# Initial loads of a two-layer transformer kernel in five groups on two queues, with the derived weights among the first row's early pieces

## The chip, the core and the metric

The kernel runs on one core of one Trainium2 chip. The metric is the device time of one execution in microseconds (us). The engines are TensorE (PE: matmuls, transposes), VectorE (DVE), ScalarE (ACT), GpSimd (POOL) and SyncE (SP, here only DMA issues); each works through its own instruction list in order, and semaphores tie the lists together.

## The reference

The input is 8 rows of 256 tokens with 128 channels. Two layers follow; each block's result is added to its input and layer-normalised.

```python
# attention of layer 0
c_kv = x @ W_dkv
q_i = (x @ idx_wq).reshape(B_, L_, N_IDX_HEAD, D_HEAD)
k_i = x @ idx_wk
s_i = jax.nn.relu(jnp.einsum('bthd,bsd->bths', q_i, k_i))
I = jnp.einsum('bths,h->bts', s_i, idx_w)
...
_, idx = jax.lax.top_k(I, kk)
key_c = (c_kv @ W_uk)[bi, idx].reshape(B_, L_, kk, N_HEAD, D_HEAD)
value = (c_kv @ W_uv)[bi, idx].reshape(B_, L_, kk, N_HEAD, D_HEAD)
c_q = x @ W_dq
query_c = (c_q @ W_uq).reshape(B_, L_, N_HEAD, D_HEAD)
delta = -2.0 * jnp.pi * jax.nn.sigmoid(raw_delta)
angles_q = jnp.arange(L_, dtype=jnp.float32)[:, None] * theta[None, :] + delta
query_r = _pope((c_q @ W_qr).reshape(B_, L_, N_HEAD, D_ROPE), angles_q[None, :, None, :])
...
return out @ W_out
# the whole
x = _layernorm(x + _L0_attn_ref(x, ...), axis=-1)
x = _layernorm(x + _L0_ffn_ref(x, ...), axis=-1)    # 8 experts, 2 taken, and a shared one
x = _layernorm(x + _L1_attn_ref(x, ...), axis=-1)   # global, then windowed attention, 16 heads
x = _layernorm(x + _L1_ffn_ref(x, ...), axis=-1)
```

## The kernel before

All weights are loaded once and stay on the core. Before the first row some weights are multiplied with each other: `w_uqT` with `w_ukT` (into `w_up3`), `w_dqT` with `w_up3` (into `wq3`, which projects the queries), `w_uvT` with `w_out` (into `wvo`), `kv_downT` with `kv_up` (into `wpj`). The turn tables are made from `raw_delta`: ACT takes a tanh and two sines (L1003 to L1006), DVE combines them with `turn_u` and `turn_v` (both in tile `q_far`) into `turn`, PE transposes that, and DVE copies it to `turns_t`.

Each of the 8 rows then passes through stages. "early" (e) takes in `x`, transposes it (L592), copies it to `xaT` (ACT L1037), multiplies it by the key and index weights (L625 to L629), makes the keys (`k_feat`, `k_rot`, `keysT`), projects and turns the first half of the queries (L596, L608), and picks the best 32 of the far tokens for each query on DVE (`best_eight`: L1294, L1296, L1299, for two tiles of tokens). The picked indices go to memory and come back broadcast as `hot_first`; DVE turns them into a 0/1 table (L1355), and PE gathers keys with it (L695). "tile1" does the second half of the queries; "queries" (q) computes scores, softmax and values of layer 0; "experts" (also in e) and "later" (l) do the rest. The letters f and t are matmuls whose result nobody reads (L986), which fill gaps of PE.

The order of pieces on each engine is a string of these letters, one string for each engine (`ORDER`); a piece runs up to the next `yield` of its stage. The order is fixed when the program is built: an engine that reaches a piece waits for its semaphores there, and all that is behind waits too.

At the start SP issues 24 loads one after another, all on one semaphore `loaded`; then come rows 0 and 1 of `x` and the late loads (`w1`, `w2`, `w3` and four smaller ones), which the experts of row 0 wait for. PE, ACT, DVE and POOL all begin with a wait for the whole of `loaded`:

```python
plan(cst[:], consts)
...
ALL = 16 * len(loads)
...
pe.wait_ge(loaded, ALL)
```

## Time and profile before

| | us |
|---|---|
| median of 3 runs | 1048.74 |
| lowest and highest | 1047.98, 1056.74 |
| the profiled execution: device time | 1054.05 |
| the profiled execution: span, first to last instruction | 1052.3 |
| PE, DVE, ACT busy in it | 987.8, 753.2, 569.3 |

The profile is of a single execution. The page gives each engine's busy time and a row of 40 digits (the busy share in tenths for each fortieth of the span, 26.3 us). A row of the timeline or of the chain of waits gives the start and the duration; "x8" is the number of instructions merged into the row; what stands in brackets is how long the engine stood idle before it, and what released it. One float32 matmul appears as two PE instructions. The granted clock is given as a share of 2.4 GHz: 1.00 is 2.4 GHz, 0.50 is 1.2 GHz.

### The profile page before, as it was taken

How to read it: one execution, taken by the hardware profiler on the slowest of the kernel's cores; microseconds unless marked ns; L12 is line 12 of the kernel's file. 1: busy time of each engine (PE TensorE's matmuls, PEld its weight loads, DVE VectorE, ACT ScalarE, POOL GpSimd, SP SyncE). 2: the span in 40 equal slices, each digit the busy share in tenths (PEclk: the TensorE clock that was granted, in tenths of full speed). 3: DMA queues.
4: the chain of work that ended last, by engine and by line, in shares of the span. 5: the costliest groups of instructions: out<-in, count | busy, mean ns of one | idle time of the engine just before them, and what ended most of it. 6: DMA issues, size and time to landing. Idle time of an engine off the chain costs nothing.

```text
span 1052.3 us, 20934 instructions
## 1 busy us (share of the span) xinstructions
PE 987.8 (94%) x7521; PEld 642.0 (61%) x7521; DVE 753.2 (72%) x2756; ACT 569.3 (54%) x1452; POOL 87.8 (8%) x132
## 2 busy tenths in 40 slices
PE   2869989999999999999999999999999999999996
PEld 1536667656665667656765666566765676566553
DVE  2375766779678886988688967887688866485443
ACT  1436433867457654767266745765466724652541
POOL 0111010101011100110010101110011000000000
PEclk9979989999999999999999999999999998999998
DMA  7020110002000200020000200020002000000000
GB/s 213 1 76 2 50 32 2 1 17 66 2 6 17 67 1 2 7 82 2 1 7 17 66 1 7 16 67 1 2 7 76 2 2 6 2 1 2 6 1 6
DMA packets 12509, 24.65 MB, mean 23 GB/s; under 512 B 4413, under 2 KB 9118, under 8 KB 10870
## 3 DMA queue, kind: packets, MB, share of 16 engines
q1 hardware_dynamic: 12406, 23.31, 7.4%
q8 instruction: 60, 0.98, 0.4%
q14 instruction: 43, 0.35, 0.1%
HBM read 22.12 MB, written 1.18 MB: 22 GB/s over the span
## 4 chain that ended last, share of the span: by engine, by line
PE 64%; DVE 23%; issue 6%; ACT 5%; SPq 1%; DVEq 0%; POOL 0%; DMA 0%; POOLq 0%; ACTq 0%
PE ps L695 6%; PE ps L817 6%; PE ps L797 5%; PE ps L986 5%; PE ps L798 4%; PE ps L707 3%; PE ps L909 3%; PE ps L744 3%; PE ps L898 3%; PE ps L730 3%; PE ps L713 2%; PE ps L891 2%; PE ps L747 2%; PE ps L608 2%; DVE q_terms L446 1%
## 5 line engine op out<-in xcount | busy, mean ns | idle before, releaser
L986 PE MATMUL ps<-hide,ident_b 128*128 128x303 bf16 x1241 | 187.2, 295 | 2.7 <-DVE neg_top L1387 2.7
L986 PEld LDWEIGHTS ps<-hide,ident_b 128*128 128x128 bf16 x1241 | 116.5, 98 | 54.4 <-issue 10.3
L1180 ACT ACTIVATE pr<-ps 128x512 f32<-128x512 f32 x160 | 86.8, 594 | 33.6 <-PE ps L898 31.8
L1084 ACT ACTIVATE probs<-sc,neg_top 128x208 f32<-128x208 f32 (+1 forms) x128 | 56.7, 443 | 82.0 <-DVE neg_top L1387 81.5
L522 POOL TENSOR_TENSOR rstd<-var_e,cst 128x2 f32<-128x2 f32 x32 | 22.4, 699 | 745.6 <-DVE var_e L1272 745.6
L1094 ACT ACTIVATE probsT<-ps 128x384 f32<-128x384 f32 x96 | 47.0, 490 | 64.5 <-PE ps L730 64.4
L1387 DVE CUSTOM_DVE_ANT_0 sc<-ps,cst 128x208 f32<-128x208 f32 (+1 forms) x128 | 44.0, 344 | 44.9 <-PE ps L713 35.9
L797 PE MATMUL ps<-xfT,w 128*128 128x256 f32 x224 | 72.7, 407 | 0.3 <-DVE hid L1444 0.3
L1130 ACT ACTIVATE th<-ps 128x256 f32<-128x256 f32 x112 | 42.3, 383 | 49.9 <-PE ps L798 48.3
L798 PE MATMUL ps<-xfT,w 128*128 128x256 f32 x224 | 67.7, 384 | 0.0
L1377 DVE TENSOR_TENSOR got<-ps,rank_turn 96x512 f32<-96x512 f32 x96 | 65.3, 680 | 2.2 <-PE ps L695 2.1
L1443 DVE SCALAR_TENSOR_TENSOR th<-th,ps 128x256 f32<-128x256 f32 x112 | 46.9, 419 | 25.6 <-ACT th L1130 24.5
L817 PE MATMUL ps<-w,hid 128*128 128x128 f32 x448 | 63.2, 286 | 0.0
L817 PEld LDWEIGHTS ps<-w,hid 128*128 128x128 f32 x448 | 53.8, 191 | 8.7 <-issue 6.9
L707 PE MATMUL ps<-keysT,q_near 64*128 64x80 f32 (+1 forms) x256 | 58.1, 307 | 0.0
L744 PE MATMUL ps<-probsT,lat_win 80*32 80x128 f32 (+1 forms) x256 | 52.2, 286 | 2.3 <-ACT probsT L1094 2.0
L695 PE MATMUL ps<-hot_low,k_split 128*96 128x512 bf16 x192 | 54.2, 392 | 0.0
L797 PEld LDWEIGHTS ps<-xfT,w 128*128 128x128 f32 x224 | 39.4, 192 | 17.7 <-DVE hid L1444 8.0
L1444 DVE SCALAR_TENSOR_TENSOR hid<-th,ps 128x256 f32<-128x256 f32 x112 | 47.1, 420 | 3.8
L707 PEld LDWEIGHTS ps<-keysT,q_near 64*128 64x128 f32 x256 | 38.3, 187 | 16.3 <-issue 8.4
L798 PEld LDWEIGHTS ps<-xfT,w 128*128 128x128 f32 x224 | 43.4, 194 | 6.2
L1396 DVE TENSOR_SCALAR probs<-probs,inv_total 128x208 f32<-128x208 f32 (+1 forms) x128 | 43.7, 342 | 4.5
(268 smaller groups left out, 2033.1 us busy)
## 6 DMA issues: line engine op xcount, KB each, us to landing
hot_low<-idx_dram SPq DMA_DIRECT2D x8, 1024.0 KB, 4.8
hot_high<-idx_dram SPq DMA_DIRECT2D x8, 512.0 KB, 7.0
hot_first<-idx_dram SPq DMA_DIRECT2D x8, 384.0 KB, 3.2
w<-in_w SPq DMA_DIRECT2D x3, 896.0 KB
xa<-in_x SPq DMA_DIRECT2D x8, 128.0 KB, 6.6
out<-fin SPq DMA_DIRECT2D x8, 128.0 KB, 1.8
cst<-in_consts SPq DMA_DIRECT2D x1, 570.0 KB
wpj<-in_wpj SPq DMA_DIRECT2D x1, 352.0 KB
```

What stands on the lines that cost most here:

```text
L695: last = nc.tensor.matmul(ps[0:FE, GATH, :], k_split[0:rows, r % 2, k, kt, :], hot[0:rows, col:col + UQ * NR], start=(i == 0), stop=(i == ...
L707: last = nc.tensor.matmul(ps[:, SCO, 0:n], q_near[:, u, :], keysT[:, r % 2, ws(u):ws(u) + n], start=True, stop=True)
L744: last = nc.tensor.matmul(o, lat_win[0:n, r % 2, w, :], pt[0:n, 0, :], start=True, stop=(u < UF), skip_group_check=True)
L797: nc.tensor.matmul(bank[:, 0:S], w1[:, k, :], xfT[:], start=True, stop=True)
L798: nc.tensor.matmul(bank[:, S:2 * S], w2[:, k, :], xfT[:], start=True, stop=True).then_inc(up_ps.sem, 1)
L817: last = nc.tensor.matmul(ps[:, B0, t * D:(t + 1) * D], hid[:, b, t * P:(t + 1) * P], w3[:, b, :], start=(b == NGB and t == 0), stop=(b == ...
L986: nc.tensor.matmul(ps[:, bank, free:free + 3 * n], ident_b[:], hide[:, 0, None, 0:n].broadcast_to([P, 3, n]), start=True, stop=True)
L1084: nc.scalar.activation(probs[:, u % 2, 0:n], sc[:, u % 2, 0:n], ACT.Exp, bias=neg_top[:, u % 2:u % 2 + 1], scale=-1.0, accum_out=total[:, ...
L1094: nc.scalar.activation(probsT[:, u % 2].rearrange("p k n -> p (k n)"), ps[:, TRN, 0:3 * P], ACT.Copy).then_inc(pt_ok.sem, 1)
L1180: nc.scalar.activation(pr[:, i % PRS, :], ps[:, C0 + i % 2, :], ACT.Exp, scale=SCALE1)\
L1377: V.tensor_tensor(got[:, u % 2].rearrange("f k (q n) -> f (k q) n", n=NR), ps[0:FE, GATH, :].rearrange("f (q n) -> f q n", n=NR), rank_tur ...
L1444: V.scalar_tensor_tensor(hid[:, k, :], th[:, k % 2], 0.5, bank[:, S:2 * S], ALU.mult, ALU.mult).then_inc(hid_ok.sem, 1)
```

## The change

- The loads become five groups with a semaphore each. SP issues `loaded_up` (`w_uqT`, `w_ukT`), then row 0 of `x`, the two turn tables, `loaded_wq` (`w_up3`, `w_dqT`), and only then the rest (`loaded`), row 1 and the late loads. ACT's own queue issues `raw_delta` and the group `loaded_key` (the first 384 columns of the constants, `w_key`, `idx_wk`, `idx_wq`). For that the two masks move to the front of the constants. `raw_delta` and `idx_wk` are laid out ready on the host: 1 load each for 4 and 2 before.
- The waits for everything at the head of PE, ACT, DVE and POOL go. DVE's memsets wait for nothing.
- The derived weights are made in pieces of row 0: the product for `w_up3` ahead of the transposes of `x`; the turn table and `wq3` behind the key and index products; `wvo`'s and `wpj`'s products behind the first query projection on PE, and their copies on DVE between the last `best_eight` and the table of `hot_first`.
- 62 filler matmuls at the head of PE's order go. The rest of PE's order and all of the other engines' are as they were.

```diff
+    cols["causal"] = (p[None] >= p[:, None]) * 1.0
+    diff = p[None] - p[:, None]
+    cols["local"] = ((diff >= 0) & (diff < WIN1)) * 1.0
...
-        plan(cst[:], consts)
-        plan(turn_u, w["turns"][0])
-        plan(turn_v, w["turns"][1])
-        plan(owner, w["owner"])
-        plan(w_dqT[:], w["w_dqT"])
...
-        for k in range(4):
-            plan(raw_delta[16 * k:16 * k + 16, :], w["raw_delta"].rearrange("(n a) -> n a", a=1))
...
+        FIRST = 3 * P
+        up_loads = [(w_uqT, w["w_uqT"]), (w_ukT, w["w_ukT"])]
+        key_loads = [(cst[:, 0:FIRST], consts[:, 0:FIRST]), (w_key[:], w["w_key"]), (idx_wk[:], w["idx_wk"]),
+                     (idx_wq[:], w["idx_wq"])]
+        turn_loads = [(raw_delta[:], w["raw_delta"]), (turn_u, w["turns"][0]), (turn_v, w["turns"][1])]
+        wq_loads = [(w_up3, w["w_up3"]), (w_dqT[:], w["w_dqT"])]
+        loads = [(w_uvT, w["w_uvT"]), (w_out, w["w_out"]), (kv_downT[:], w["kv_downT"]), (kv_up[:], w["kv_up"]),
+                 (cst[:, FIRST:], consts[:, FIRST:]),
+                 (idx_w[:], w["idx_w"].rearrange("(a n) -> a n", a=1).broadcast_to([P, NI])), (owner, w["owner"]),
+                 (wg[:], w["wg"]), (norm_w[:], w["norm_w"]), (wpj[:], w["wpj"])]
...
+        MASKS, TURN, QUERY, REST = 1, 2, 3, 4
...
-            for dst, src in loads:
-                sp.dma_start(dst, src).then_inc(loaded, 16)
...
+            for dst, src in up_loads:
+                sp.dma_start(dst, src).then_inc(loaded_up, 16)
             load_row(0)
+            for dst, src in turn_loads[1:]:
+                sp.dma_start(dst, src).then_inc(loaded_turn, 16)
+            for dst, src in wq_loads:
+                sp.dma_start(dst, src).then_inc(loaded_wq, 16)
+            for dst, src in loads:
+                sp.dma_start(dst, src).then_inc(loaded, 16)
             load_row(1)
             for dst, src in late_loads:
...
-            pool.wait_ge(loaded, ALL)
...
-            pe.wait_ge(loaded, ALL)
...
-            pe.wait_ge(derived_dve, 1)
-            nc.tensor.matmul(ps[:, 5, :], w_dqT[:], w_up3.rearrange("q h f -> q (h f)"), start=True, stop=True)
...
-            pe.wait_ge(derived_dve, 2)
+            def derive_up():
+                pe.wait_ge(loaded_up, 16 * len(up_loads))
+                for h in range(H0):
+                    last = nc.tensor.matmul(ps[0:CQ, GATH, h * LAT:(h + 1) * LAT], w_uqT[:, h, :], w_ukT[:, h, :],
+                                            start=True, stop=True)
+                last.then_inc(derived_pe, 1)
+
+            def derive_queries():
+                pe.wait_ge(derived_dve, TURN)
+                pe.wait_ge(loaded_wq, 16 * len(wq_loads))
+                for t in range(2 * NT):
+                    last = nc.tensor.transpose(ps[:, TRN, t * 2 * ROPE:(t + 1) * 2 * ROPE], turn[:, t * P:(t + 1) * P],
+                                               ident[0:2 * ROPE, 0:2 * ROPE])
+                nc.tensor.matmul(ps[:, GATH, :], w_dqT[:], w_up3.rearrange("q h f -> q (h f)"), start=True,
+                                 stop=True).then_inc(derived_pe, 1)
+
+            def derive_rest():
+                pe.wait_ge(loaded, ALL)
+                for h in range(H0):
+                    last = nc.tensor.matmul(ps[0:LAT, C0 + h // 4, (h % 4) * D:(h % 4 + 1) * D], w_uvT[:, h, :],
+                                            w_out[:, h, :], start=True, stop=True)
+                last = nc.tensor.matmul(ps[:, C2, 0:3 * KV * HD], kv_downT[:], kv_up[:], start=True, stop=True)
+                last.then_inc(derived_pe, 1)
...
             def early_stage(r):
+                if r == 0:
+                    derive_up()
+                    pe.wait_ge(loaded_key, 16 * len(key_loads))
                 pe.wait_ge(x_ok[r % 2], 16 * (r // 2 + 1))
...
                 tiles_T(B0, xa[:, r % 2]).then_inc(xaT_ps.sem, 1)
+                if r == 0:
+                    pe.wait_ge(derived_dve, MASKS)
                 yield
 
                 pe.wait_ge(xaT_ok.sem, xaT_ok.at(r))
...
                 nc.tensor.matmul(ps[:, B1, 0:S], idx_wq[:, P:2 * P], xaT[:], start=True,
                                  stop=True).then_inc(idx_ps.sem, 1)
+                if r == 0:
+                    derive_queries()
...
+                if r == 0:
+                    pe.wait_ge(derived_dve, QUERY)
                 project_queries(r, 0)
+                if r == 0:
+                    derive_rest()
...
+                if r == 0:
+                    pe.wait_ge(derived_dve, REST)
                 for t in range(NT):
...
-            act.wait_ge(loaded, ALL)
-
+            act.dma_start(*turn_loads[0]).then_inc(loaded_turn, 16)
+            for dst, src in key_loads:
+                act.dma_start(dst, src).then_inc(loaded_key, 16)
+
+            act.wait_ge(loaded_turn, 16 * len(turn_loads))
             nc.scalar.activation(dlt[:, 0:1], raw_delta[:], ACT.Tanh, scale=0.5).then_inc(derived_act, 1)
             act.wait_ge(derived_act, 1)
...
-            dve.wait_ge(loaded, ALL)
...
+            def derive_masks():
+                dve.wait_ge(loaded_key, 16 * len(key_loads))
+                V.tensor_copy(ident_b[:], ident)
+                for a, name in enumerate(("causal", "local")):
+                    last = V.tensor_scalar(hide[:, a, :], c(name), 30000.0, -30000.0, ALU.mult, ALU.add)
+                last.then_inc(derived_dve, 1)
+
+            def derive_turn():
+                dve.wait_ge(loaded_turn, 16 * len(turn_loads))
+                dve.wait_ge(derived_act, 2)
+                V.tensor_tensor(dlt[:, 3:4], dlt[:, 2:3], dlt[:, 2:3], ALU.mult).then_inc(ready, 1)
+                dve.wait_ge(ready, 2)
+                V.tensor_scalar(dlt[:, 4:5], dlt[:, 3:4], 2.0, -1.0, ALU.mult, ALU.add).then_inc(ready, 1)
+                dve.wait_ge(ready, 3)
+                V.tensor_scalar(turn[:], turn_v, dlt[:, 1:2], None, ALU.mult).then_inc(ready, 1)
+                dve.wait_ge(ready, 4)
+                V.scalar_tensor_tensor(turn[:], turn_u, dlt[:, 4:5], turn[:], ALU.mult, ALU.add).then_inc(ready, 1)
+                dve.wait_ge(ready, 5)
+                V.tensor_copy(rank_turn[0:2 * ROPE, :], turn[:, 2 * S:2 * S + NR])
+                dve.wait_ge(loaded_wq, 16 * len(wq_loads))
+                dve.wait_ge(derived_pe, 1)
+                V.tensor_copy(w_up3[:, :, ROPE:FN],
+                              ps[0:CQ, GATH, 0:H0 * LAT].rearrange("q (h l) -> q h l", h=H0)).then_inc(derived_dve, 1)
+
+            def derive_queries():
+                dve.wait_ge(derived_pe, 2)
+                V.tensor_copy(turns_t[:].rearrange("p k t f -> p (k t f)"), ps[:, TRN, 0:2 * NT * 2 * ROPE])
+                V.tensor_copy(wq3[:].rearrange("d h f -> d (h f)"), ps[:, GATH, :]).then_inc(derived_dve, 1)
+                dve.wait_ge(derived_dve, QUERY)
+
+            def derive_rest():
+                dve.wait_ge(loaded, ALL)
+                V.tensor_copy(owner_b[:], owner)
+                dve.wait_ge(derived_pe, 3)
+                for h in range(4):
+                    V.tensor_copy(wvo[h * LAT:(h + 1) * LAT], ps[0:LAT, C0:C0 + 2, h * D:(h + 1) * D])
+                kk = KV * HD
+                V.tensor_copy(wpj[:, 0, H1 * HD:NQK], ps[:, C2, 0:kk])
+                V.tensor_copy(wpj[:, 0, NQK + H1 * HD:2 * NQK], ps[:, C2, kk:2 * kk])
+                V.tensor_copy(wpj[:, 0, 2 * NQK:NPJ], ps[:, C2, 2 * kk:3 * kk]).then_inc(ready, 1)
+                dve.wait_ge(ready, 6)
+                for a in range(2):
+                    last = V.tensor_scalar(wpj[:, a, :], wpj[:, a, :], norm_w[:, a:a + 1], None, ALU.mult)
+                last.then_inc(derived_dve, 1)
...
             def early_stage(r):
+                if r == 0:
+                    derive_masks()
+                    derive_turn()
...
                 V.tensor_copy(idxT[:, 2, :], ps[:, B1, 0:S]).then_inc(idx2_ok.sem, 1)
+                if r == 0:
+                    derive_queries()
...
+                if r == 0:
+                    dve.wait_ge(loaded, ALL)
                 rank_sum(r, 0, J0)
...
+                if r == 0:
+                    derive_rest()
                 dve.wait_ge(ir_ok.sem, ir_ok.at(r, 16))
...
-        "effefffffffffffffffffffffffffffefffffeefffffffffffffffffffffffffffffffffffffffffeffffeeqttteffffffff"
...
+        "eeefffffeeffffffffeffffeeqtttefffffffffffeqqqtttteffffffffffqqqtttttttffffffffqqqqqqqqqeqqqeeqeqeqqq"
...
-        "idx_wq": g["L0_attn_idx_wq"], "idx_wk": g["L0_attn_idx_wk"], "idx_w": g["L0_attn_idx_w"],
-        "raw_delta": g["L0_attn_raw_delta"], "wg": g["L0_ffn_Wg"],
+        "idx_wq": g["L0_attn_idx_wq"], "idx_wk": np.tile(g["L0_attn_idx_wk"], (1, 2)), "idx_w": g["L0_attn_idx_w"],
+        "raw_delta": np.tile(g["L0_attn_raw_delta"], 4)[:, None], "wg": g["L0_ffn_Wg"],
```

PE from the first instruction, in the kernel before (`q_near`, `q_far` host the weights that are multiplied; bank `ps` is the destination):

```order
L570 MATMUL ps<-q_near 64x32 x8
L574 MATMUL ps<-q_near 32x128 x8
L577 MATMUL ps<-kv_up,kv_downT 128x96
L580 MATMUL ps<-q_far,w_dqT 128x512
L582 MATMUL ps<-cst,turn 128x64 x4
L592 MATMUL ps<-cst,xa 128x128 x2
L986 MATMUL ps<-hide,ident_b 128x303 x2
L625 MATMUL ps<-w_key,xaT 128x96 x2
```

The same place in the changed kernel, where L563 is L570 of before, L589 is L592, L571 is L582 and L573 is L580:

```order
L563 MATMUL ps<-q_near 64x32 x8
L589 MATMUL ps<-cst,xa 128x128 x2
L627 MATMUL ps<-w_key,xaT 128x96 x2
L629 MATMUL ps<-xaT,idx_wk 128x256
L630 MATMUL ps<-xaT,idx_wq 128x256
L631 MATMUL ps<-xaT,idx_wq 128x256
L571 MATMUL ps<-cst,turn 128x64 x4
L573 MATMUL ps<-q_far,w_dqT 128x512
L640 MATMUL ps<-cst,k_rot 64x128 x2
```

Of the products of weights only the first still stands ahead of row 0's transposes; the turn transposes and the one with `w_dqT` are behind the key products, and the fillers are gone. PE at the first projection of queries, before (L596 the projection, L608 the transposes of the turned queries):

```order
L645 MATMUL ps<-cst,keysT 80x32 x12
L596 MATMUL ps<-wq,xaT 128x512
L986 MATMUL ps<-hide,ident_b 128x303 x41
L608 MATMUL ps<-cst,q_near_t 64x128 x8
L986 MATMUL ps<-hide,ident_b 128x303 x4
```

and changed (L593 is L596, L605 is L608, L996 is L986):

```order
L649 MATMUL ps<-cst,keysT 80x32 x12
L593 MATMUL ps<-wq,xaT 128x512
L579 MATMUL ps<-q_near 32x128 x8
L581 MATMUL ps<-kv_up,kv_downT 128x96
L996 MATMUL ps<-hide,ident_b 128x303 x8
L605 MATMUL ps<-cst,q_near_t 64x128 x8
```

33 of the 41 fillers have made way for the products for `wvo` and `wpj`. DVE at the table of `hot_first` in row 0, before (L1296 and L1301 end the last `best_eight`):

```order
L1296 MAX_INDEX idx_u<-top,rank_in 128x8
L1301 CAST idx_b<-idx_u 128x32
L1355 TENSOR_SCALAR hot_first<-hot_first,cst 96x2048
L1308 TENSOR_SCALAR q_low<-ps 128x256
L1377 TENSOR_TENSOR got<-ps,rank_turn 96x512
```

and changed:

```order
L1329 CAST idx_b<-idx_u 128x32
L1268 CAST owner_b<-hid 24x1408
L1271 COPY wvo<-ps 32x256 x4
L1273 COPY wpj<-ps 128x32
L1274 COPY wpj<-ps 128x32
L1275 COPY wpj<-ps 128x32
L1278 TENSOR_SCALAR wpj<-wpj,norm_w 128x352 x2
L1392 TENSOR_SCALAR hot_first<-hot_first,cst 96x2048
```

Ten instructions have come from DVE's head to between the last index and the table.

## Rows read from the trace of the kernel before

**Rows 1.** The page: the span, and PE in 40 slices.

```profile
span 1052.3 us, 20934 instructions
PE   2869989999999999999999999999999999999996
```

**Rows 2.** Timeline of SP's queue: start, duration of the issue, destination and source.

```profile
1.19 1.18 SPq L474 DMA_DIRECT2D q_far<-in_turns  x2
4.21 0.60 SPq L474 DMA_DIRECT2D q_near<-in_w_ukT  x1
6.76 0.59 SPq L474 DMA_DIRECT2D w_key<-in_w_key  x1
9.29 1.82 SPq L474 DMA_DIRECT2D raw_delta<-in_raw_delta  x4
13.50 0.94 SPq L477 DMA_DIRECT2D xa<-in_x  x2
```

**Rows 3.** Windows: stretch, length, five engines' busy us; last: clock, DMA share, GB/s.

```profile
1.00:4.00 3.00, 0.00 (x0) 0.00 (x0) 0.00 (x0) 1.02 (x1) 0.00 (x0) 1.00 0.73 233
4.00:10.00 6.00, 0.00 (x0) 0.00 (x0) 0.00 (x0) 0.00 (x0) 0.00 (x0) 1.00 1.00 198
10.00:13.00 3.00, 0.00 (x0) 0.00 (x0) 0.00 (x0) 0.00 (x0) 0.00 (x0) 1.00 0.16 18
13.00:15.40 2.40, 0.00 (x0) 0.00 (x0) 0.00 (x0) 0.00 (x0) 0.00 (x0) 1.00 0.70 200
```

**Rows 4.** Chain of waits, from the last load to the turn transposes.

```profile
13.03 2.37 DMA kv_up<-in_kv_up
...
17.36 3.55 PE ps L574 x16
20.90 0.68 PE ps L577 x2
...
26.63 2.07 PE ps L580 x2
28.70 0.44 PE ps L582 x4
```

**Rows 5.** Timeline of ACT and DVE in the same stretch.

```profile
15.42 0.20 ACT L1003 ACTIVATE dlt<-raw_delta 64x1 f32<-64x1 f32 x1 [13.40 <-DMA kv_up<-in_kv_up]
17.00 0.87 DVE L1220 CAST owner_b<-hid 24x1408 bf16<-24x1408 f32 x1
17.05 0.19 ACT L1006 ACTIVATE dlt<-dlt 64x1 f32<-64x1 f32 x1
21.95 1.69 DVE L1230 COPY wvo<-ps 32x256 f32<-32x256 f32 x4
24.07 0.72 DVE L1237 TENSOR_SCALAR wpj<-wpj,norm_w 128x352 f32<-128x352 f32 x2
24.70 0.14 DVE L1239 TENSOR_TENSOR dlt<-dlt 64x1 f32<-64x1 f32 x1
29.16 0.69 DVE L1249 COPY wq<-ps 128x512 f32<-128x512 f32 x1 [2.59 <-PE ps L582]
```

**Rows 6.** Timeline of row 0: the keys, the first queries.

```profile
30.96 0.39 ACT L1037 ACTIVATE xaT<-ps 128x256 f32<-128x256 f32 x1 [13.73 <-PE ps L592]
31.40 1.17 PE L625 MATMUL ps<-w_key,xaT 128*128 128x96 f32 x4
34.73 0.60 ACT L1041 ACTIVATE idxT<-ps 128x512 f32<-128x512 f32 x1 [3.39 <-PE ps L629]
38.61 0.29 DVE L1326 TENSOR_TENSOR k_feat<-k_log,ps 128x128 f32<-128x128 f32 x1 [3.04 <-ACT k_log L1048]
42.30 5.49 PE L986 MATMUL ps<-hide,ident_b 128*128 128x303 bf16 x41
48.83 1.03 PE L608 MATMUL ps<-cst,q_near_t 128*64 128x128 f32 x8 [1.03 <-issue]
```

**Rows 7.** Timeline of row 0: the table of picked tokens, the gather, a transpose group.

```profile
69.94 0.18 DVE L1301 CAST idx_b<-idx_u 128x32 bf16<-128x32 uint32 x1
70.03 0.74 DVE L1355 TENSOR_SCALAR hot_first<-hot_first,cst 96x2048 bf16<-96x2048 bf16 x1
70.92 1.48 PE L695 MATMUL ps<-hot_first,k_split 96*96 96x512 bf16 x3 [8.15 <-DVE hot_first L1355]
76.68 1.89 PE L608 MATMUL ps<-cst,q_near_t 128*64 128x128 f32 x8
```

**Rows 8.** Windows around that gather, columns as in group 3.

```profile
65.00:70.00 5.00, 0.00 (x0) 0.00 (x0) 3.88 (x17) 0.00 (x0) 0.00 (x0) 0.50 0.07 25
```

117 lines of the change are left out of this document (30 added, 87 removed).

## Prediction

> **What bounds the kernel now.** I read the page first: the span is 1052.3 us, and PE's digits stand at 9 in nearly every slice; 2, 8 and 6 are the first three [rows 1]. The kernel runs at the pace of a fixed order on PE from row 1 on; only the head leaves PE idle. So the worth of this change is the worth of an earlier row 0, and I read the head: SP's queue, the DMA windows, the chain of waits and the timeline, in that order.
>
> SP's queue shows issues of 0.6 us for tiles of 64 partitions and for `w_key`, and of 0.43 to 0.47 for the others, one behind another [rows 2]. The windows show what the DMA engines did meanwhile: full at 198 GB/s from 4 to 10 us, but only 0.16 busy from 10 to 13 us, where SP spends its time on tiny loads, four of them for `raw_delta` (1.82 us) [rows 2, 3]. The last load is issued at 13.03 and is there at 15.40, and only then does any engine begin [rows 4]. Next come about 15 us of derived weights in one chain: PE's products, DVE's copies, the turn table, `wq3` [rows 4, 5]. ACT copies the transposed `x` at 30.96 after standing idle for 13.73 us, and the key products begin at 31.40 [rows 6]. That time, 31.40, is the one to compare with.
>
> A second place matters. In row 0 PE stands for 8.15 us before the first gather, until DVE has made `hot_first`, 0.09 us behind the last index [rows 7]. There DVE sets the end, so whatever is put on DVE ahead of that table is paid.
>
> **The change, part by part.**
>
> *Loads.* SP now starts with `w_uqT` and `w_ukT` (192 KB), `x` (128) and the turns (272); ACT issues `raw_delta` and the key group (432 KB: 192 of constants, 48, 64 and 128). SP's five issues take 2 x 0.6 + 0.47 + 1.18 us, so the last turn is issued from about 3.05 us; ACT's five take about 2.3 us at SP's prices and end near 3.0 us (no row shows an issue by ACT; below by nothing, above by 5 x 0.6). Lower bound of the landing: 3.05 + 2.37, the time that the last load took from its issue [rows 4], so 5.4 us. Upper bound for a full DMA: the 1024 KB at 198 GB/s from 1.2 us on [rows 2, 3] are through at 6.5, and with about 1 us for the end of a transfer that makes 7.5 us. The first 3 us moved more, 233 GB/s, but mostly the constants' long rows [rows 3]. These are rather like the loads of the 198 stretch, so I take 7.5.
>
> *ACT.* Its list is in order, and the copy of `x` now stands behind the tanh and the sines, which wait for the turns. These took from 15.42 to 17.24 [rows 5], so 1.82 us, the loading of the sine's table included: 7.5 + 1.82 = 9.3. PE has the first product (no longer than the 3.55 of the next one [rows 4]) and the transposes of `x` done by then, since `w_uqT` and `w_ukT` are the first bytes of all. From the copy to the key products it was 0.44 us (30.96 to 31.40) [rows 6], so they begin at 9.76 instead of 31.40: **21.64 us earlier**.
>
> *Turn table and `wq3`.* They are now beside the key stretch. DVE: 9.3 + 1.93 (24.70 to 26.63) [rows 4, 5] and at most 0.69 for the copy into `w_up3` make 11.9, before PE is through with the keys at 9.76 + 3.33 = 13.1 (31.40 to 34.73) [rows 6]. PE's part is 2.07 + 0.44 = 2.51 us [rows 4], to 15.6; DVE's two copies are 0.69 and half as much [rows 5], to 16.7. `k_feat` has its `k_log` at 38.61 - 21.64 = 16.97 [rows 6]. So this is hidden behind ACT's two table loads with 0.3 us to spare; uncovered it costs what it exceeds that by.
>
> *`wvo` and `wpj` on PE.* The products took 3.55 + 0.68 = 4.23 us [rows 4]. The cover is the way of the queries over ACT and DVE, from 42.30 to 48.83, 6.53 us, in which PE only ran 41 fillers of 0.134 us [rows 6]. With 8 fillers left it is 4.23 + 1.07 = 5.3, at half clock for the fillers 6.4. Both are hidden; without the cover it would be 5.3 us. The wait for the rest group is over before: the whole work of the DMA engines was 0.73 x 3 + 1.00 x 6 + 0.16 x 3 + 0.70 x 2.4 = 10.35 us [rows 3], so even all together it is landed around 13 us, and PE comes there at 42.30 - 21.64 = 20.7.
>
> *`wvo`, `wpj` and `owner_b` on DVE.* 0.87 + 1.69 us, then 0.43 for three copies (23.64 to 24.07) and 0.63 for the norms (24.07 to 24.70) [rows 5]: 3.6 us, ten instructions, right behind the last index and ahead of the table. Behind them queue `hot_first`, for which PE already waits [rows 7], and the second `q_low`. The transfer of the second indices is issued by SP on `idx_b`, ahead of this block, and so is not late. Nothing covers the block: **3.6 us later**. The bound below is nothing, if the gather were not next on the path; the row says that it is.
>
> *Fillers.* 62 go, none of which anyone waited for; the gaps that they filled no longer exist, or are shorter. Their effect can only be the clock. The granted clock is 1.00 in the head's windows [rows 3] and 0.50 (1.2 GHz) after PE has stood at the gather [rows 8]; the same eight transposes take 1.03 us before it and 1.89 behind it [rows 6, 7]. I take nothing, and keep as a bound that the key stretch and two such groups run at half clock: 3.33 + 2 x 1.03 = 5.4 us. The Trainium skill (TensorE: Matmul & The Clock Gate, The HAM clock gate) says that the array is at the low clock by default and only activity releases it. By it the removed fillers count against the change, and the products put in their place count for it; it is the third rival below.
>
> *POOL.* Its wait for the loads now stands at its first use in the queries of row 0, long behind; nothing.
>
> **Sum.** -21.64 + 3.6 = -18.0 us. The profiled execution took 1054.05 us; it lies 5.3 above the median of the runs. The head does not depend on that difference, so I take the sum from the median: 1048.74 - 18.04 = **1030.7 us**. It carries to the end because everything behind is tied by order and semaphores, and no load is late: the late loads are issued earlier too.
>
> **The rivals.**
>
> 1. *The two queues share one set of DMA engines, and all groups land together.* The engines were full from 4 to 10 us [rows 3]. If the first groups come only with the last bytes, that is at 1.2 + 10.35 + 1 = 12.55 us instead of 7.5, and the gain falls by 5.05: 1035.7 us. For it speaks the 198 GB/s at a share of 1.00, against it the stretch at 0.16.
> 2. *The block on DVE is hidden*, by something else that is late at the gather: 1027.1 us. Against it is the releaser in the row [rows 7].
> 3. *PE stays at 1.2 GHz* through row 0's first pieces: up to 5.4 us, 1036.1. For it: PE now has a pause of at least 1.4 us (15.6 to 17.0) after only some 6 us of work. Against it: these are short beside the 8.15 us in front of the gather [rows 7].
> 4. *The gain does not carry*: something in rows 1 to 7 holds the end where it was, 1048.7 us. Against it is PE at 9 throughout [rows 1].
> 5. *The other side: ACT's queue is starved by SP's.* If the DMA engines serve SP's list first, the key group comes behind the late loads. Those are 3 x 896 KB and 0.26 MB more, 14.9 us at 198 GB/s [rows 3]. That puts it at 12.55 + 14.9 = 27.45 us. The key products follow 1.2 us later at the earliest (two transposes, under half of the 1.89 of eight, their copy and its 0.44 [rows 6, 7]), at 28.65, 2.75 earlier than now; with the block of 3.6 the end is 0.85 later, 1049.6. It decides from 31.40 - 3.6 - 1.2 = 26.6 us on: a key group that lands later than that makes the kernel slower. Nothing in the trace of before shows two queues side by side.
>
> **How the numbers follow.** Chances: my forecast 0.60, with its own range 1028 to 1034 (landing from 5.4 us on, and small shifts in the median); rival 1 0.14; rival 2 0.05; rival 3 0.12; rival 4 0.06; rival 5 0.03. 1% of this kernel is 10.5 us, about what a measurement can tell from no change: faster by more than that is below 1038.3. That takes in the forecast and rivals 1 to 3, 0.91, of which I take off 0.03 for two of them at once. The range of 1026 to 1038 leaves out rivals 4 and 5 and the tails.
>
> **What would show it.** Right: the first key product starts between 7.7 and 10.5 us; `k_feat` follows it by 7.2 us; the products for `wvo` end before the transposes of the first queries are due; PE's wait for `hot_first` grows from 8.15 to about 11.7 us. Wrong: a key product behind 14 us (rivals 1, 5), `k_feat` released by PE instead of ACT, transposes of 1.89 us per eight in the first pieces (rival 3), or digits of PE in rows 1 to 7 that differ from before (rival 4).

## The result, and the profile after

The changed kernel takes 1039.43 us (median of 4 runs, 1038.59 to 1040.25). The kernel before took 1052.74 us in the same comparison (median of 4, 1047.98 to 1056.84). The ratio is 0.987 [0.984, 0.990], so 13.3 us are gained and not 18.0, and the time lies 1.4 us above the upper end of the range. Two later comparisons of the same two programs gave 15.4 and 14.7 us.

The page of the changed kernel, its span and PE in 40 slices with the clock below, against [rows 1]:

```profile
span 1036.8 us, 20812 instructions
...
PE   6779899999999999999999999999999999999996
...
PEclk9969989999999999999999999999999998999998
```

PE's first three digits were 2, 8, 6 and are 6, 7, 7. From the seventh slice on it is 9 in both, but for the last (6): rows 1 to 7 keep their pace.

The timeline of ACT, DVE and PE up to the transposes of row 0's first queries (start, duration, engine, line, operation, in brackets the idle time before it and its releaser):

```profile
4.73 1.91 PE L563 MATMUL ps<-q_near 64*64 64x32 f32 x16 [4.73 <-DMA q_near<-in_w_ukT]
7.67 0.20 ACT L1016 ACTIVATE dlt<-raw_delta 64x1 f32<-64x1 f32 x1 [2.52 <-DMA q_far<-in_turns]
9.67 0.38 ACT L1050 ACTIVATE xaT<-ps 128x256 f32<-128x256 f32 x1 [0.19 <-PE ps L589]
10.20 1.14 PE L627 MATMUL ps<-w_key,xaT 128*128 128x96 f32 x4 [0.56 <-ACT xaT L1050]
13.99 0.60 ACT L1054 ACTIVATE idxT<-ps 128x512 f32<-128x512 f32 x1 [3.94 <-PE ps L631]
17.93 0.29 DVE L1359 TENSOR_TENSOR k_feat<-k_log,ps 128x128 f32<-128x128 f32 x1 [0.49 <-ACT k_log L1061]
21.88 2.08 PE L593 MATMUL ps<-wq,xaT 128*128 128x512 f32 x2
23.88 3.62 PE L579 MATMUL ps<-q_near 64*32 64x128 f32 x16
28.10 2.21 PE L996 MATMUL ps<-hide,ident_b 128*128 128x303 bf16 x8
30.10 1.91 PE L605 MATMUL ps<-cst,q_near_t 128*64 128x128 f32 x8
```

These answer [rows 5, 6]. The turns are there at 7.67, and the key products begin at 10.20 instead of 31.40. But from there on the pieces are longer than they were: the key stretch takes 3.79 us (10.20 to 13.99) against 3.33, the projection 2.08 against 1.12, and eight transposes take 1.91 against 1.03. The five fillers between the keys and the projection take 1.47 us where the same five in the kernel before took 0.81.

The place of the gather, against [rows 7]:

```profile
53.07 0.18 DVE L1329 CAST idx_b<-idx_u 128x32 bf16<-128x32 uint32 x1
53.16 0.87 DVE L1268 CAST owner_b<-hid 24x1408 bf16<-24x1408 f32 x1
53.96 1.69 DVE L1271 COPY wvo<-ps 32x256 f32<-32x256 f32 x4
56.09 0.72 DVE L1278 TENSOR_SCALAR wpj<-wpj,norm_w 128x352 f32<-128x352 f32 x2
56.72 0.74 DVE L1392 TENSOR_SCALAR hot_first<-hot_first,cst 96x2048 bf16<-96x2048 bf16 x1
57.61 1.49 PE L703 MATMUL ps<-hot_first,k_split 96*96 96x512 bf16 x3 [11.70 <-DVE hot_first L1392]
```

The ten instructions hold the table up for 3.56 us, and PE's wait grew from 8.15 to 11.70 us. What is gained over the kernel before, read at the same instructions of the two traces:

| place | before | after | earlier by |
|---|---|---|---|
| first key product | 31.40 | 10.20 | 21.20 |
| `k_feat` | 38.61 | 17.93 | 20.68 |
| first projection | 41.34 | 21.88 | 19.46 |
| transposes of the first queries | 48.83 | 30.10 | 18.73 |
| first sum of the ranks (DVE) | 54.13 | 36.98 | 17.15 |
| last `idx_b` of row 0 | 69.94 | 53.07 | 16.87 |
| `hot_first`, row 0 | 70.03 | 56.72 | 13.31 |
| `hot_first`, row 1 | 126.20 | 112.91 | 13.29 |

From the key products to the last index 4.33 us of the lead are lost, 3.56 more in DVE's block, and row 1 then carries what is left. Of the 4.33 us, 4.05 are lost up to the first rank sum; the other 0.28 lie on DVE between that sum and the last index (16.09 us against 15.81). 1052.74 - 13.31 is 1039.43, the median. That it meets so exactly is luck, as the next section shows.

### The profile page after: what moved, and what is told of

It is laid out like the page before. It is cut to its first block, busy times and chain, and to the rows that moved or that the text cites. A ratio compares the mean times of both kernels' runs of the same rounds, so it can differ in the third digit from the quotient of the medians.

```text
span 1036.8 us, 20812 instructions
## 1 busy us (share of the span) xinstructions
PE 983.6 (95%) x7459; PEld 637.8 (62%) x7459; DVE 753.7 (73%) x2756; ACT 568.5 (55%) x1452; POOL 87.7 (8%) x132
## 4 chain that ended last, share of the span: by engine, by line
PE 65%; DVE 24%; issue 5%; ACT 4%; DMA 1%; DVEq 0%; POOL 0%; ACTq 0%; POOLq 0%
PE ps L703 7%; PE ps L827 6%; PE ps L807 5%; PE ps L996 4%; PE ps L808 4%; PE ps L715 3%; PE ps L919 3%; PE ps L752 3%; PE ps L908 3%; PE ps L738 3%; PE ps L721 3%; PE ps L901 2%; PE ps L605 2%; PE ps L755 2%; DVE q_terms L434 1%
## 5 line engine op out<-in xcount | busy, mean ns | idle before, releaser
L996 PE MATMUL ps<-hide,ident_b 128*128 128x303 bf16 x1179 | 180.2, 297 | 2.8 <-DVE neg_top L1424 2.8
L996 PEld LDWEIGHTS ps<-hide,ident_b 128*128 128x128 bf16 x1179 | 110.9, 99 | 52.7 <-issue 9.6
```

The source lines that it names most:

```text
L996: nc.tensor.matmul(ps[:, bank, free:free + 3 * n], ident_b[:], hide[:, 0, None, 0:n].broadcast_to([P, 3, n]), start=True, stop=True)
```

## The experiments

A change is read from the medians only where the runs lie apart, and otherwise from the rows of the head. Three theories stood behind the runs. **Clock:** the 4.33 us are PE at 1.2 GHz, because fillers went or because other products took their place. **Block:** DVE's 3.56 us are on the path to the end. **Loads:** the gain is the grouping and its two queues, or it is something else, such as the derived weights being moved.

### Both kernels again

The unchanged files of the kernel before and of the changed one, in a comparison of their own.

> The kernel before as it is, profiled a second time. Its runs so far fall in two groups, near 1048.3 and near 1056.8 us, 8 us apart. Theory T: the two groups are the same program with PE at 1.2 GHz for longer at one or two places of rows 0 to 1 (the profiled execution of 1054.05 us had such stretches at 65 to 78, 88.8 to 92 and 143 to 151 us); a profile of the other group shows a different sum of time at 1.2 GHz. Rival: the difference is spread over the whole span. In either case the runs again show values near both 1048 and 1056.8.

> The changed kernel as it is, as the comparison for the others of this job, with a second profile. Theory C (PE's clock): from the first key product at 10.2 us to the first rank sum at 37.0 us the changed kernel lost 4.0 us of its lead of 21.2 us because PE ran at 1.2 GHz until about 33 us; a second execution should show the same, a lead of 16.5 to 17.5 us at the rank sum, within 1 us. Rival V (chance of that one execution): the eight transposes of the first queries take 1.0 us and the lead at the rank sum is 20 us or more. Time 1038 to 1041 us.

`before_again`: 1049.9 us (median of 10, 1048.37 to 1056.9), ratio 0.998 [0.995, 1.001]; the kernel before beside it had 1053.56. So medians of one kernel lie 3 to 4 us apart. The run was to show where its two groups of times, near 1049 and near 1055 us, differ; the profile fell in the same group as the first one, and this stays open. `after_again`: 1038.2 us (1035.31 to 1042.88), 0.987 [0.982, 0.992]. In this second pair of traces the lead is 21.62 us at the key products, 18.42 at the first rank sum and 14.57 at `hot_first`: the same two losses, of 3.5 and 3.6 us. What lies behind row 1's `hot_first` took 923.9 us in the first profile of the changed kernel and 920.5 in the second. Behind the head, stretches of 3 to 7 us at 1.2 GHz lie at other places in each execution: the clock column has one at 862 us in the first profile of the changed kernel, none there in the second, and two, at 518 and 866 us, in the third. So a difference of 2 or 3 us between two programs must be read at the head's own rows, and not from the totals.

### Twelve fillers put back, and dummy products on zeros

The first letters of PE's order (`e` an early piece, `f` a filler; what follows is unchanged):

```diff
-        "eeefffffeeffffffff"
+        "effeffffffffffefffffeeffffffff"
```

> The changed kernel with 12 of the 62 removed filler matmuls back at the head of PE's order: two between the transposes of x and the key products, ten behind the product for wq3, where PE stood idle from 16.4 to 19.0 us. Theory C (clock): PE reaches 2.4 GHz before the first query projection, that projection takes about 1.1 us instead of 2.08 and the eight transposes 1.0 instead of 1.91; of the 4.0 us lost up to the rank sum 2.5 to 4 come back: ratio to the changed kernel 0.996 to 0.998, 2 to 4 us faster. Rival B (only DVE's block of 3.6 us explains the miss): the fillers fill idle time and nothing changes, within 1 us; if the clock stays low, ten fillers at 0.25 us just fit into the pause.

`fill`: 1035.17 us (1034.86 to 1038.67), 0.983 [0.979, 0.987], 3.0 less than `after_again` beside it. The runs of the two overlap, so the total alone shows no gain. PE in the timeline of `fill`:

```profile
21.07 1.13 PE L593 MATMUL ps<-wq,xaT 128*128 128x512 f32 x2
22.12 1.93 PE L579 MATMUL ps<-q_near 64*32 64x128 f32 x16
28.54 1.75 PE L605 MATMUL ps<-cst,q_near_t 128*64 128x128 f32 x8 [2.96 <-issue]
```

In this execution, with ten more fillers behind the key products, the projection takes 1.13 us instead of 2.08 and the `wvo` products 1.93 instead of 3.62, though two more fillers ahead of the keys made these no faster (14.40 - 10.58 = 3.82 us). `warm` and `no_rest` below have the same ten fillers, and there the projection takes 2.08 us again, so ten are not enough in every execution. And behind the products and 8 fillers PE waits 2.96 us in `fill`, and the transposes are slow again (1.75, where 1.0 was expected).

The stretch from the first key product to the first rank sum says it in one number for each trace: 22.73 us before, and 22.85 when repeated; 26.78 and 26.05 in the changed kernel (25.32 in a third trace); 24.95 in `fill`, which is only 0.37 below the best of the three.

`warm` is `fill` with nine matmuls on zeros, four ahead of the first product and five behind it, where PE had nothing to do. Of the edit, the second place:

```diff
                 if r == 0:
                     derive_up()
+                    warm(5)
                     pe.wait_ge(loaded_key, 16 * len(key_loads))
```

> As the one with 12 fillers, and in addition nine matmuls of 128x512 on tiles that are zero (their result is overwritten): four from about 2.9 us, ahead of the first product of weights, five behind it. Theory C: PE is at 2.4 GHz by the key products, which take 2.1 us instead of 3.75; the lead at the rank sum is 21 us or more, 4 to 5 us faster than the changed kernel. If zeros don't raise the clock, it is the same as with 12 fillers alone. Rival B: no change.

`warm`: 1038.02 us (1035.33 to 1039.98), 0.986 [0.981, 0.991]. The key stretch falls to 3.33 us (10.11 to 13.44), the length of before [rows 6], but the projection is back at 2.08 and the products at 3.62. The stretch to the rank sum is 24.48 us. The expected 4 to 5 us did not come. The total is 2.9 above `fill`, though the head is 0.5 shorter: totals of four runs don't decide here. Nor is the key stretch settled: in `no_rest`, without these nine, it takes 3.42 us. In this execution PE was fast at the `wq3` product (1.07) and slow again at the projection.

### The rest products left out

This kernel leaves out the products for `wvo` and `wpj`, their copies, the norms and `owner_b` (their tiles hold constants or unscaled weights), and has 41 fillers in the place of the products, as before.

```diff
-                for h in range(H0):
-                    last = nc.tensor.matmul(ps[0:LAT, C0 + h // 4, (h % 4) * D:(h % 4 + 1) * D], w_uvT[:, h, :],
-                                            w_out[:, h, :], start=True, stop=True)
-                last = nc.tensor.matmul(ps[:, C2, 0:3 * KV * HD], kv_downT[:], kv_up[:], start=True, stop=True)
...
-                V.tensor_copy(owner_b[:], owner)
...
+            V.memset(wvo[:], 0.01)
+            V.memset(owner_b[:], 1.0)
```

> The changed kernel without the products for wvo and wpj, without their copies and the one of owner_b (wvo and owner_b are filled with a constant at the start; wpj stays as loaded), so the output is another; PE has its fillers back there: 2, 10 and 41. Two parts of the miss in one run, told apart in the trace. Block theory: hot_first starts 3.6 us earlier by the missing DVE block alone, and PE waits 8.1 us for it instead of 11.7. Clock theory: the small products (64x32, 32 rows out) are what lets the clock fall in row 0's second half; without them the transposes of the first queries take 1.0 us and not 1.75 to 1.9, and the first rank sum starts at 34.0 to 35.0 instead of 36.0 to 37.0. Both right: hot_first at about 50.0 to 51.5 against 55.8 and 56.7, and 5 to 7 us less in all than the changed kernel. Rival (the gather waits for something else too): hot_first is earlier, but the gather is not.

`no_rest`: 1033.47 us (1030.88 to 1034.79), 0.981 [0.975, 0.987]. PE in its timeline:

```profile
13.74 1.07 PE L573 MATMUL ps<-q_far,w_dqT 64*128 64x512 f32 x2
20.44 2.08 PE L588 MATMUL ps<-wq,xaT 128*128 128x512 f32 x2
22.31 5.94 PE L991 MATMUL ps<-hide,ident_b 128*128 128x303 bf16 x41
28.51 1.03 PE L600 MATMUL ps<-cst,q_near_t 128*64 128x128 f32 x8 [0.26 <-issue]
51.00 1.49 PE L698 MATMUL ps<-hot_first,k_split 96*96 96x512 bf16 x3 [8.18 <-DVE hot_first L1378]
```

Behind 41 fillers the transposes take 1.03 us, as before, and the stretch from the keys to the rank sum is 23.75 us; of the 1.0 that it is still above the 22.73, 0.4 lies ahead of the projection and 0.6 between its start and the transposes. `hot_first` is at 50.11: 3.5 of the 6.6 us that this is earlier than in the changed kernel are the block (PE's wait is 8.18), 3.1 lie ahead of the last index, with the clock and the products in them. In the total 4.7 to 6.9 are left against the three medians of the changed kernel, which come from other comparisons. DVE's stretch from the rank sum to the last index is 16.11 us here too, with PE at 2.4 GHz, so the 0.28 us are not the clock's. The other traces have 16.09 to 16.11 as well, but for `rest_early` (15.85); the cause is not shown.

### DVE's block one row later

```diff
-                if r == 0:
-                    derive_rest()
                 dve.wait_ge(ir_ok.sem, ir_ok.at(r, 16))
...
+                if r == 1:
+                    derive_rest()
                 dve.wait_ge(idx_ps.sem, idx_ps.at(r))
```

> The changed kernel with only DVE's block (owner_b, wvo, wpj: 3.6 us) moved: from ahead of hot_first to ahead of row 1's first key copies, where DVE stood idle for 2.17 us. PE's work is as it was. Block theory: hot_first and the gather come 3.6 us earlier, and PE's wait falls from 11.7 to 8.1 us; of that 1.4 us is lost again where the block is now, so 2.2 us less at row 1's key copies and in all. Rival (the longer pause costs nothing that the low clock behind it would not take anyway): within 1 us of the changed kernel in all.

`rest_late`: 1040.05 us (1036.14 to 1043.91), 0.986 [0.979, 0.993]. The four runs spread over 8 us, so they show no gain and would hide the expected one of 2.2. PE and DVE in its timeline:

```profile
54.04 1.49 PE L703 MATMUL ps<-hot_first,k_split 96*96 96x512 bf16 x3 [8.14 <-DVE hot_first L1392]
...
67.69 0.87 DVE L1268 CAST owner_b<-hid 24x1408 bf16<-24x1408 f32 x1
70.61 0.71 DVE L1278 TENSOR_SCALAR wpj<-wpj,norm_w 128x352 f32<-128x352 f32 x2
71.25 0.28 DVE L1353 TENSOR_SCALAR k_low<-ps 128x128 f32<-128x128 f32 x1
```

and that last instruction in the changed kernel:

```profile
73.52 0.29 DVE L1351 TENSOR_SCALAR k_low<-ps 128x128 f32<-128x128 f32 x1 [2.17 <-PE ps L631]
```

The wait in front of the gather is 8.14 again, and `hot_first` is 3.57 us earlier. But row 1's `k_low`, which stood behind 2.17 us of idle time, now stands directly behind the block, and the lead over the changed kernel's first trace is 2.3 us there, as expected, and 1.1 at row 1's `hot_first` (112.91 to 111.84). This last step isn't the block's: from `k_low` to `hot_first` of row 1 the three traces of the changed kernel take 39.4, 40.8 and 39.4 us, and `rest_late` 40.6. A block of 3.56 us was moved out of one place of the path into another that covers 2.2 us of it.

### All waits back at the head

```diff
                 if r == 0:
+                    pe.wait_ge(loaded, ALL)
                     derive_up()
...
             def derive_masks():
+                dve.wait_ge(loaded, ALL)
...
+            act.wait_ge(loaded, ALL)
             act.wait_ge(loaded_turn, 16 * len(turn_loads))
```

> The changed kernel with PE, ACT and DVE (but for the memsets) waiting for all the groups before they begin, as before; issues, queues and order of the derived weights stay. It tells the share of the grouping from that of the rest. The last load of the rest group was issued at 9.7 us and the DMA engines were full, so I expect the group landed at 12.5 to 13.5 us; the first product of weights then begins there, the first key product at 17.0 to 18.0 (the transposes of x behind 1.9 us of product, the tanh and sines beside it), 7 to 8 us later than in the changed kernel, of whose gain that is about half. In all 6 to 8 us slower than the changed kernel. Rival (the DMA engines are the bound and the groups land nearly together): less than 3 us.

`all_wait`: 1047.9 us (median of 10, 1046.41 to 1051.66), 0.995 [0.992, 0.998]. ACT and PE in its timeline:

```profile
14.54 0.20 ACT L1018 ACTIVATE dlt<-raw_delta 64x1 f32<-64x1 f32 x1 [5.30 <-DMA wpj<-in_wpj]
14.56 1.91 PE L563 MATMUL ps<-q_near 64*64 64x32 f32 x16 [14.56 <-DMA wpj<-in_wpj]
17.65 1.14 PE L628 MATMUL ps<-w_key,xaT 128*128 128x96 f32 x4 [0.56 <-ACT xaT L1052]
```

The last byte is there at 14.5 us, 0.9 earlier than before [rows 4], and 1 us later than expected. The key products are 7.45 us later than in the changed kernel and 13.75 earlier than before; of these 13.75, 6.8 are left at `hot_first` (70.03 to 63.22), and 5.5 (by the ratio) in the total. So of the 21.2 us at the key products about a third is the grouping, and nearly two thirds are the weights that no longer stand ahead of row 0 (0.9 of the 13.75 is the earlier last byte). Of the gain in the total, the larger part (some 8 of 13 to 15 us, from medians of different comparisons) needs the groups, since what moving the weights costs later (clock and block, 7 us) is paid either way.

### One queue

The same groups, all issued by SP: the first weights, the key group, row 0 of `x`, all three turn loads, then as in the changed kernel.

```diff
-            act.dma_start(*turn_loads[0]).then_inc(loaded_turn, 16)
-            for dst, src in key_loads:
-                act.dma_start(dst, src).then_inc(loaded_key, 16)
...
+            for dst, src in key_loads:
+                sp.dma_start(dst, src).then_inc(loaded_key, 16)
             load_row(0)
```

> The changed kernel with ACT's five loads issued by SP: behind w_uqT and w_ukT the four of the key group, then x, raw_delta, the turns and the rest. It undoes the second queue alone. Sequencer theory: the last turn is issued 2.3 to 2.6 us later (at about 5.6 instead of 3.2 us), so the tanh starts at about 9 to 10 us instead of 7.5, and the first key product is 1.5 to 2.5 us later. Bandwidth theory (full DMA engines set the landing, both queues share them, and what counts is the bytes ahead): the tanh and the first key product within 0.7 us of the changed kernel's.

`one_queue`: 1039.97 us (1038.79 to 1046.07), 0.988 [0.981, 0.995]. The window of 4 to 7 us (length, five engines' busy time, clock, DMA share, GB/s) of the changed kernel, and behind it that of `one_queue`, with its first activation and key product:

```profile
4.00:7.00 3.00, 1.91 (x16) 1.77 (x16) 0.00 (x0) 1.15 (x1) 0.00 (x0) 1.00 1.03 271
```

```profile
4.00:7.00 3.00, 2.21 (x18) 1.93 (x18) 0.50 (x3) 0.00 (x0) 0.00 (x0) 1.00 0.65 176
8.71 0.20 ACT L1014 ACTIVATE dlt<-raw_delta 64x1 f32<-64x1 f32 x1 [6.69 <-DMA q_far<-in_turns]
10.93 1.14 PE L629 MATMUL ps<-w_key,xaT 128*128 128x96 f32 x4 [3.70 <-ACT xaT L1048]
```

One queue leaves the DMA engines at a share of 0.65 and the turns come 1.04 us later; the key products start 0.73 later (0.5 to 0.95 against the three traces of the changed kernel). Neither theory fits whole: the first wanted the tanh at 9 us or later (it starts at 8.71) and the key products at least 1.5 us later, the second at most 0.7 us for both. In the total this can't be seen. The second queue is a small part of the change.

### Where the rest products should stand

`after_third` is the changed kernel once more. `split` makes half of the `wvo` products and `wpj` behind `derive_queries` and the other half behind the first projection, with 24 fillers there, and moves DVE's copies to where their products are ready; `split_nofill` is the same with 8 fillers there, and without the two that `split` has ahead of the key products. Of `split`:

```diff
-                for h in range(H0):
+                for h in (2 * part, 2 * part + 4, 2 * part + 1, 2 * part + 5):
...
                 if r == 0:
                     derive_queries()
+                    derive_rest(0)
...
                 project_queries(r, 0)
                 if r == 0:
-                    derive_rest()
+                    derive_rest(1)
```

`rest_early` makes all of them behind `derive_queries` (the keys still under way on ACT and DVE), copies them behind `k_rot` and has 18 fillers in their old place and two ahead of the key products:

```diff
                 if r == 0:
                     derive_queries()
+                    derive_rest()
                 yield
...
                 project_queries(r, 0)
-                if r == 0:
-                    derive_rest()
...
                 V.tensor_copy(k_rot[:, :, ROPE:FN], k_feat[:, :, 2 * ROPE:FE]).then_inc(krot_ok.sem, 1)
+                if r == 0:
+                    derive_rest()
```

> The changed kernel a third time, as the comparison for the others of this job and for the scatter of its profile: hot_first of row 0 on DVE starts at 55.5 to 57.0 us, that of row 1 at 112.5 to 113.5 us, whatever the clock does in between. In all 1038 to 1040 us.

> The changed kernel with the rest group's products cut in two and put where their engines stood idle. PE: one half of wvo's products and wpj's behind the product for wq3 (PE stood idle for 2.7 us there), the other half behind the first query projection, followed by 24 fillers; 2 fillers ahead of the key products. DVE: two of wvo's copies, owner_b and wpj behind k_rot, where DVE stood idle for 5.1 us, the other two copies behind the first q_low (2.8 us idle). Block theory: the 3.6 us ahead of hot_first are gone whole, since they now lie in idle time. Clock theory: dense fillers behind the small products bring PE to 2.4 GHz before the transposes of the first queries. Both: hot_first of row 0 at 50 to 52.5 us (the kernel without these products had 50.1), that of row 1 at 106 to 109; 4 to 7 us faster than the changed kernel. If only the block counts: hot_first of row 0 at 52 to 53.5, 2.5 to 4 us faster.

> The same cut, with the changed kernel's fillers (8 in place of 24 behind the second half, none ahead of the key products). It parts block from clock. Block theory alone: no different from the one with 24 fillers, within 0.7 us. Clock theory: the first queries' transposes take 1.6 to 1.9 us again and hot_first of row 0 is 1 to 2.5 us later than with 24 fillers.

> The changed kernel with the whole of the rest group's products on PE behind the product for wq3 and all of DVE's block behind k_rot; 18 fillers behind the first projection, 2 ahead of the key products. The block is then free of hot_first, but the products (4.3 us at 1.2 GHz, from 16.4 us) outlast the pause up to the keys' transposes, which become due at 19.0: they and the projection are about 1.8 us later. Block theory with this price: hot_first of row 0 at 53 to 54.5 us, about 2 us faster than the changed kernel; if PE runs at 2.4 GHz there, 51 to 52.5.

| | us | ratio | PE's wait | `hot_first`, row 0 | `k_low`, row 1 | `hot_first`, row 1 |
|---|---|---|---|---|---|---|
| `after_third` | 1040.37 | 0.985 [0.981, 0.989] | 11.71 | 55.48 | 74.56 | 113.94 |
| `split_nofill` | 1039.34 | 0.984 [0.979, 0.989] | 8.14 | 53.95 | 73.02 | 112.42 |
| `split` | 1035.73 | 0.981 [0.977, 0.985] | 8.15 | 52.15 | 69.09 | 108.49 |
| `rest_early` | 1033.51 | 0.979 [0.975, 0.984] | 8.15 | 51.24 | 66.65 | 107.47 |

PE in the timeline of `split_nofill`, of `split`, and of `rest_early` with DVE's block:

```profile
30.26 1.89 PE L608 MATMUL ps<-cst,q_near_t 128*64 128x128 f32 x8 [2.00 <-issue]
```

```profile
30.58 1.04 PE L608 MATMUL ps<-cst,q_near_t 128*64 128x128 f32 x8
```

```profile
15.80 1.93 PE L579 MATMUL ps<-q_near 64*32 64x128 f32 x16
18.81 0.87 DVE L1267 CAST owner_b<-hid 24x1408 bf16<-24x1408 f32 x1
29.93 1.04 PE L605 MATMUL ps<-cst,q_near_t 128*64 128x128 f32 x8 [2.84 <-issue]
```

`split` and `split_nofill` differ in fillers alone, 18 of them. With these the transposes start 0.3 us later, take 1.04 us instead of 1.89, and the first `hot_first` is 1.8 us earlier. That fits all the traces: behind 18, 24 or 41 fillers the eight transposes take 1.03 or 1.04 us (`rest_early`, `split`, `no_rest`), behind 8 they take 1.32 to 1.91 (all the others). At row 1's `hot_first` the two are 3.9 us apart, but 2.1 of this can be chance: from row 0's `hot_first` to row 1's `k_low` it takes 19.1 us in `split_nofill` and 16.9 in `split`, and 16.8, 16.5 and 19.1 in the three traces of the changed kernel. `after_third` itself missed what was expected of it in all three figures (55.48, 113.94, 1040.37), by up to 0.4 us.

`rest_early` is the fastest complete kernel, 6.9 us below `after_third` beside it, with no run of the one among those of the other (4.7 to 6.9 against the three medians of the changed kernel), and 21.6 below the kernel before beside it. In it the block costs nothing at the gather (it lies in DVE's idle time), the products take half as long behind the keys' fp32 products, and PE leaves the low clock sooner behind the gather. How much of the 6.9 is its 12 fillers was not parted; between `split` and `split_nofill` fillers alone made 1.8 at `hot_first`. The windows behind the gather, of `rest_early` and then of the changed kernel:

```profile
60.00:65.00 5.00, 4.05 (x40) 2.99 (x41) 3.55 (x7) 3.27 (x8) 0.00 (x0) 1.00 0.00 0
```

```profile
60.00:65.00 5.00, 4.91 (x24) 2.70 (x24) 3.72 (x10) 3.35 (x10) 3.35 (x5) 0.50 0.04 8
65.00:70.00 5.00, 5.00 (x29) 3.54 (x27) 3.40 (x7) 3.22 (x8) 0.00 (x0) 0.50 0.00 0
```

From the gather's start to row 1's `k_low` it takes 14.5 us in `rest_early` (52.13 to 66.65) and 15.9 in the changed kernel (57.61 to 73.52); before it was 14.6 (70.92 to 85.55). Whether the order brings this isn't shown: `no_rest`, with the same wait of 8.2 us, took 15.9, and the changed kernel took 15.6 and 18.2 in its other two traces.

## Why the prediction was wrong

**Start of row 0: right.** The tanh stands at 7.67 us (forecast 7.5), the key products at 10.20 and 9.98 (9.76), 21.2 and 21.6 us earlier (21.64). The 7.5 held a term of about 1 us for the end of a transfer, which no row shows; the turns came at 7.67. One detail was off: the key group, with it the identity that the transposes of `x` need, came only at 8.9 us, behind the upper bound of 7.5 that was given for it, so that these start at 8.95; the sines of ACT hid this but for 0.19 us.

**Turn table and `wq3`, products on PE: right.** `k_feat` is released by ACT's `k_log`. It follows the first key product by 7.73 us and not by 7.2, since the key stretch is slower. The products and 8 fillers take 6.4 us, the higher of the two figures for them, and the transposes start behind them at 30.10 without idle time. That is nearly covered: where PE stood idle before the transposes (`no_rest`, `split_nofill`), they start 8.07 and 8.06 us behind the start of such a projection, here 8.22.

**Block on DVE: right.** 3.56 us against 3.6, PE's wait 11.70 against 11.7; `rest_late`, `split` and `no_rest` bring it back to 8.14 to 8.18. What the step did not ask is what taking it away would bring: `rest_late` shows that it is no free 3.6 us, if it only goes to the head of row 1: 2.3 us are left there.

**The step that failed is "Fillers": "I take nothing".** PE ran row 0's first pieces at 1.2 GHz, and this cost 4.05 us from the key products to the rank sum (3.2 and 2.5 in the traces of `after_again` and `after_third`, against `before_again`). This was rival 3, given 0.12. That the cost comes near its bound of 5.4 is luck: the key stretch grew by 0.46 us and not by 3.33, two groups of transposes by 0.88 and 0.15 and not by 1.03 each, and the rest lies in fillers, small products of the keys and the projection, which the bound left out. The step rested on the granted clock of 1.00 in the head's windows [rows 3], and that is the misreading. Two windows of 20 to 24 us, of the changed kernel and of `after_again`, in both of which the projection takes 2.08 us:

```profile
20.00:24.00 4.00, 4.00 (x20) 1.84 (x19) 0.01 (x1) 1.93 (x4) 0.00 (x0) 1.00 0.27 95
```

```profile
20.00:24.00 4.00, 4.00 (x20) 1.90 (x19) 0.24 (x1) 1.85 (x3) 0.00 (x0) 0.50 0.27 92
```

The same work in the same time reads 1.00 in one trace and 0.50 in the other: near the start of a program the column doesn't tell the clock, the durations do. In the first trace the column reads 1.00 in every window up to 50 us, where it falls for the first time; in the second it fell at 17 to 18 us, and agrees with the durations from there on. And durations stood in the prediction's own rows. The `wq3` product took 2.07 us in the kernel before [rows 4] and takes 1.07 in `no_rest`; the `wvo` products took 3.55 [rows 4] and take 1.93 in `fill`. So PE ran its head at 1.2 GHz before, too, in spite of the 1.00, up to the last key product. This took 0.60 us, and 1.06 in the changed kernel. From there the kernel before kept 2.4 GHz, with 27 and 41 fillers in PE's pauses:

```profile
34.10 0.60 PE L629 MATMUL ps<-xaT,idx_wq 128*128 128x256 f32 x2
39.74 0.38 PE L636 MATMUL ps<-cst,k_rot 128*64 128x128 f32 x2 [1.53 <-DVE k_rot L1330]
41.34 1.12 PE L596 MATMUL ps<-wq,xaT 128*128 128x512 f32 x2
```

and in `after_again`, where the clock had risen as well and fell in the pause that the 27 fillers had filled:

```profile
14.14 1.22 PE L573 MATMUL ps<-q_far,w_dqT 64*128 64x512 f32 x2
18.83 0.60 PE L640 MATMUL ps<-cst,k_rot 128*64 128x128 f32 x2 [3.47 <-DVE k_rot L1363]
```

That fillers bring the clock back is shown by `split` against `split_nofill`. No run has all 62 back beside the products, so what the removed fillers cost and what the small products in their place cost is not parted. The Trainium skill (TensorE: Matmul & The Clock Gate, The HAM clock gate), set beside the step in the prediction, had said that the low clock is the default and only activity releases it; the durations agree with it, the step did not.

**The base: 4.0 of the 8.7 us of error.** The sum was made from 1048.74, the median of three runs. The medians of the same kernel beside later runs were 1052.74 to 1055.11, that of `before_again` 1049.9, and its single runs went from 1047 to 1059. From 1052.74 the same sum gives 1034.7. The profiled execution's own 1054.05, "5.3 above the median", gives 1036.0. Three runs that reach from 1047.98 to 1056.74 don't fix a median to 4 us. Together: 4.0 (base) + 4.33 (4.05 for the clock, 0.28 open) + 0.44 (start) is 8.8, less 0.04 for the block. That the parts meet the total so closely is chance, as the scatter of the medians says.

**The rivals.** Landing all together (1) and starvation of ACT's queue (5) did not happen. The hidden block (2) fell by the 11.70. That the gain doesn't carry (4) fell by the 13.29 us at row 1's `hot_first`. The range failed because it never put the clock and the base together: each alone stays below 1038. Of "faster by more than 1%" (0.88) the ratio of 0.987 [0.984, 0.990] bears out the 1%, but the figure given for it, below 1038.3 us, hung on the same low base and was missed.

## What to carry to other kernels

Read the state of PE's clock from the durations of one product that comes at several places, above all near a program's start, and not from the clock column alone. Fillers on an idle PE can be worth something where real products follow: price their removal at the difference between the two durations of what follows. Here 18 fillers were worth 1.8 us (`split` against `split_nofill`), and the head without its 62 lost 2.5 to 4 us. Work moved off a critical head still costs what the engine's idle time at the new place doesn't cover; look for idle time of *both* engines that it needs (here behind the keys, before the first queries), which was worth 4.7 to 6.9 us more with the same products and copies and 12 fillers again.

## What was not expected of the hardware

- In the changed kernel PE was busy for all of 20 to 24 us, and the projection still took 2.08 us; 41 fillers behind the same projection of 2.08 us in `no_rest` had the transposes at 1.03. With the `wvo` products and 8 fillers in their place they took 1.32 to 1.91. Why is not settled here. With nine matmuls on zeros ahead the keys took 3.33 us, but 3.42 to 3.82 in executions without them, and the projection 2.08.
- Loading a table took ACT 1.28 us each time; two of them, not PE's or DVE's weights, set when `k_feat` was ready.
- Two queues filled the DMA engines (share 1.03, 271 GB/s against 0.65, 176 from 4 to 7 us), and row 0 had only 0.5 to 0.95 us of it.
